# Queries, keys and values of a transformer layer made in an earlier stage and kept in DRAM

### What is the reference?

```python
def _attn(x, ln_g, ln_b, Wq, bq, Wk, bk, Wv, bv):      # B, T, D = 16, 512, 128; H = 16
    mu, var = mean(x), var(x)
    xn = (x - mu) * rsqrt(var + 1e-5) * ln_g + ln_b
    q = (xn @ Wq + bq).reshape(B, T, H, D // H)
    k = (xn @ Wk + bk).reshape(B, T, H, D // H)
    v = (xn @ Wv + bv).reshape(B, T, H, D // H)
    attn = einsum('bnhd,bmhd->bnmh', q, k) / sqrt(D // H)
    return einsum('bnmh,bmhd->bnhd', softmax(attn, axis=2), v).reshape(B, T, D)

def _expert(x, w1, w2, w3):                             # 256 hidden features
    return (silu(x @ w1.T) * (x @ w3.T)) @ w2.T

xn = layernorm(x)
return x + _attn(xn, ...) + (sum of the 2 shared experts of xn) + (top 2 of 8 routed experts of xn, weighted)
```

### What does the change do?

- In `shared_block` TensorE multiplies the transposed tokens by the three weight matrices in plain fp32, batch by batch, two rounds behind the shared experts. VectorE first scales the tokens by the second norm's factor, kept as a row in DRAM and loaded over all partitions. Gain and bias of the norm are folded into weights and biases. ScalarE empties the bank, and three DMAs store queries, keys and values in DRAM. The bias of the values goes into the output of the shared experts.
- Beside the first routed tiles GpSimd splits queries and keys of batch 0, and DMAs build its stacks.
- Attention loads queries, keys and values from DRAM; its transposes and projections, and ScalarE's evictions of them, are gone. GpSimd still splits, and ScalarE still places the values. Its loop goes over six batches at a time instead of two.
- To make room, the rings of gates and products have 4 places instead of 8, and tiles that attention no longer reads live only as long as routing and the shared stage. The shared stage has no loop any more.

```diff
+        def scale_tokens(dve, m):
+            dve.wait_ge(scale_loaded, m * 16 + 16)
+            if m:
+                dve.wait_ge(made_filled, 3 * m)
+            dve.tensor_tensor(zT[:, :], xnT[:, m, :], scale_of[:, :], ALU.mult).then_inc(z_ready, 1)
+        def project(pe, m, i):
...
+            else:
+                pe.wait_ge(made_read, 3 * m + i)
+            if KINDS[i] == "v":
+                for t in range(NB):
+                    mm = pe.matmul(ps_made[:, t * P:(t + 1) * P], zT[:, t * P:(t + 1) * P], wp[:, i, :],
+                                   start=True, stop=True)
+            else:
+                mm = pe.matmul(ps_made[:, :], wp[:, i, :], zT[:, :], start=True, stop=True)
+            mm.then_inc(made_filled, 1)
+        def read_made(act, m, i):
+            act.wait_ge(made_filled, 3 * m + i + 1)
...
+            if KINDS[i] == "q":
+                op = act.activation(dst, ps_made[:, :], ACT.Identity, bias=bias[:, 0:1], scale=SCALE)
...
+            op.then_inc(made_read, 1)
         def while_tensor(pe, n, u):
...
+            m = n - AFTER
+            if 0 <= m < B and u < len(KINDS):
+                project(pe, m, u)
         def while_sync(sp, n):
...
+                for i, dst in enumerate((q_dram[m], k_dram[m], v_dram[m].rearrange("p n d -> p (n d)"))):
+                    sp.dma_start(dst, made[:, m % 2, i, :]).then_inc(made_stored[m % 2], 16)
 def routed_block
+    def while_sync(sp, n):
...
+        if 0 <= n - 4 < GROUPS:
+            stacks["load_stacks"](sp, 0, 0, n - 4)
+    def while_pool(pool, n):
...
+        elif n == 1:
+            stacks["split_q"](pool, 0, 0)
+        elif n == 2:
+            stacks["split_k"](pool, 0, 0)
 def attention_block
-        EXTRA = {(0, 6): "vt", (1, 6): "xa", (2, 6): "q", (3, 1): "k", (3, 6): "v"}
+        TURN = 6
+        PLACE_AT = (1, 13)
-                elif kind == "vt":
-                    pe.wait_ge(t_freed, prep_unit("v", n)[0] + 1)
-                    t_free(unit)
-                    turn_blocks(ps_t[:, at, :], vT[:, :].rearrange("p (n q) -> p n q", q=P)).then_inc(t_filled, 1)
-                else:
-                    w = "qkv".index(kind)
-                    pe.wait_ge(xa_lo_ready, n + 1)
-                    t_free(unit)
-                    pe.matmul(ps_t[:, at, :], wp_hi[:, w, :], xaT_hi[:, :], start=True, stop=False)
-                    pe.matmul(ps_t[:, at, :], wp_hi[:, w, :], xaT_lo[:, :], start=False, stop=False)
-                    pe.matmul(ps_t[:, at, :], wp_lo[:, w, :], xaT_hi[:, :], start=False, stop=True).then_inc(t_filled, 1)
+            pool.memset(v_one[:, :, :, :, 0:PAIR_ROWS], 0.0).then_inc(v_ones, 1)
+            pool.memset(v_one[:, :, :, :, 2 * PAIR_ROWS:3 * PAIR_ROWS], 0.0).then_inc(v_ones, 1)
+            pool.memset(v_one[:, :, :, :, 2 * PAIR_ROWS - 1:2 * PAIR_ROWS], 1.0).then_inc(v_ones, 1)
```

More of the change, by code:

```diff
@@ L104, in prenorm_attention_moe @@
             shared_block(nc, for_routing, picker)
[L105 to L115, removed]
+        stacks = stack_room(nc, outer, env)
@@ new lines, in prenorm_attention_moe, with stack_room, sb, sem @@
+        routed_block(nc, env, stacks)
+        attention_block(nc, env, stacks)
+def stack_room(nc, ctx, env):
+    q_dram, k_dram, ones = (env[k] for k in ("q_dram", "k_dram", "ones"))
+    T, DH, GROUPS = (env[k] for k in ("T", "DH", "GROUPS"))
+    def sb(name, shape, dt=F32):
+        return ctx.enter_context(nc.sbuf_tensor(name, shape, dt))
+    def sem(name):
+        return ctx.enter_context(nc.semaphore(name))
+    q_terms = sb("q_terms", [P, 2, TERMS, T], F32R)
+    k_terms = sb("k_terms", [P, 2, TERMS, T], F32R)
+    q_stack = sb("q_stack", [P, GROUPS, T], F32R)
+    k_stack = sb("k_stack", [P, GROUPS, T], F32R)
+    q_in = sb("q_in", [P, T])
+    k_in = sb("k_in", [P, T])
+    q_loaded = sem("q_loaded")
+    k_loaded = sem("k_loaded")
+    terms_set = sem("terms_set")
+    hi_terms = sem("hi_terms")
+    lo_terms = sem("lo_terms")
+    stacks_loaded = [sem(f"stacks_loaded{g}") for g in range(GROUPS)]
+    def twice(v):
+        return v.rearrange("p (o t) -> p o t", o=1).broadcast_to([P, 2, T])
+    def load_queries_keys(sp, n):
+        for src, dst, loaded in ((q_dram, q_in, q_loaded), (k_dram, k_in, k_loaded)):
+            rows = src[n] if isinstance(n, int) else src[bass.ds(n, 1)].rearrange("o p t -> (o p) t")
+            sp.dma_start(dst[:, :], rows).then_inc(loaded, 16)
+    def set_terms(pool):
+        pool.memset(q_terms[:, :, SHIFT_SLOT, :].bitcast(F32), 0.0).then_inc(terms_set, 1)
+        pool.memset(k_terms[:, :, SHIFT_SLOT, :].bitcast(F32), 1.0).then_inc(terms_set, 1)
+    def split_q(pool, n, par):
+        pool.wait_ge(q_loaded, n * 16 + 16)
+        pool.tensor_tensor(q_terms[:, par, HI_SLOTS_Q[0]:HI_SLOTS_Q[1] + 1, :], twice(q_in[:, :]),
+                           twice(ones[:, 0:1].broadcast_to([P, T])), ALU.mult).then_inc(hi_terms, 1)
+        pool.wait_ge(hi_terms, n * 2 + 1)
+        pool.tensor_tensor(q_terms[:, par, LO_SLOT_Q, :], q_in[:, :],
+                           q_terms[:, par, HI_SLOTS_Q[0], :].bitcast(F32), ALU.subtract).then_inc(lo_terms, 1)
+    def split_k(pool, n, par):
+        pool.wait_ge(k_loaded, n * 16 + 16)
+        pool.tensor_tensor(k_terms[:, par, HI_SLOTS_K[0]:HI_SLOTS_K[1] + 1:2, :], twice(k_in[:, :]),
+                           twice(ones[:, 0:1].broadcast_to([P, T])), ALU.mult).then_inc(hi_terms, 1)
+        pool.wait_ge(hi_terms, n * 2 + 2)
+        pool.tensor_tensor(k_terms[:, par, LO_SLOT_K, :], k_in[:, :],
+                           k_terms[:, par, HI_SLOTS_K[0], :].bitcast(F32), ALU.subtract).then_inc(lo_terms, 1)
+    def load_stacks(sp, n, par, g):
+        sp.wait_ge(lo_terms, n * 2 + 2)
+        rows = GROUP * DH
+        for stack, terms in ((k_stack, k_terms), (q_stack, q_terms)):
+            sp.dma_start(stack[:, g, :].bitcast(F32),
+                         terms[g * rows:(g + 1) * rows, par].bitcast(F32)).then_inc(stacks_loaded[g], 16)
+    return locals()
@@ new lines, in attention_block @@
+def attention_block(nc, env, stacks):
+    out, v_dram = (env[k] for k in ("out", "v_dram"))
+    q_stack, k_stack, lo_terms, stacks_loaded, split_q, split_k, load_queries_keys, load_stacks = (
+        stacks[k] for k in ("q_stack", "k_stack", "lo_terms", "stacks_loaded", "split_q", "split_k",
+                            "load_queries_keys", "load_stacks"))
+    B, T, D, NB, DH, HEADS, GROUPS, ROWS, G_ALL = (
+        env[k] for k in ("B", "T", "D", "NB", "DH", "HEADS", "GROUPS", "ROWS", "G_ALL"))
+    routed_dram, base_dram, ident, picks, slots = (
+        env[k] for k in ("routed_dram", "base_dram", "ident", "picks", "slots"))
@@ L217, in ahead, with t_use @@
             return not fixed(b) or b * GROUPS + g + 2 < G_ALL
[L219 to L244, removed]
+        def t_use(b, r, g, k):
+            return b * PER_T + (g * UNITS + k), (r * PER_T + g * UNITS + k) % BANKS
         def s_slots(b):
@@ L281, in batches @@
             body(1, 1)
[L282 to L286, removed]
+            with hinted_loop(nc, eng, 0, (B - 4) // TURN) as turn:
+                for r in range(2, TURN + 2):
+                    body(turn * TURN + r, r)
+            body(B - 2, B - 2)
+            body(B - 1, B - 1)
         def half(b, par):
@@ L320, in load_shift, with body @@
                              shift[:, par, :].bitcast(F32)).then_inc(shift_loaded, 16)
+            sp.wait_ge(lo_terms, 2)
+            load_queries_keys(sp, 1)
+            load_values(0)
             load_base(0, 0)
-            sp.wait_ge(terms_set, 2)
-            for g in range(GROUPS):
-                load_stacks(0, 0, g)
             load_shift(0, 0, UNITS + 3)
-            def body(b, par):
+            def body(b, r):
+                par = r % 2
                 for g in range(GROUPS):
@@ L337, in body @@
                     if has_next(b):
-                        sp.wait_ge(t_filled, t_base(b) + (t_off(b, g, UNITS - 1) + 1))
-                        load_stacks(b + 1, 1 - par, g)
+                        sp.wait_ge(t_filled, t_use(b, r, g, UNITS - 1)[0] + 1)
+                        load_stacks(sp, b + 1, 1 - par, g)
+                    if g == 0 and prepares(b):
+                        load_queries_keys(sp, b + 2)
+                    if g == 0 and has_next(b):
+                        load_values(b + 1)
             batches(sp, body)
@@ L500, in scores, with scores_turned @@
                           start=True, stop=True, tile_position=(j * ROWS, 0)).then_inc(s_filled, 1)
-            def scores_turned(b, g, k):
+            def scores_turned(b, r, g, k):
                 m, j = k // GROUP, k % GROUP
-                off = t_off(b, g, k)
-                t_free(t_base(b) + off)
+                unit, at = t_use(b, r, g, k)
+                t_free(unit)
                 rows = slice(j * ROWS, (j + 1) * ROWS)
-                pe.matmul(ps_t[:, t_bank(b, off), :], k_stack[rows, g, m * P:(m + 1) * P], q_stack[rows, g, :],
```

(161 more changed lines are left out.)

284 lines of the change are left out of this document (89 added, 195 removed).

### What does the profiler show before the change?

The page is one execution under the profiler, slowest core; times in us unless marked ns, Lnnn a source line. Parts: engine busy times, 40 slices in busy tenths (PEclk is TensorE's granted clock), DMA queues, the critical chain, the costliest instruction groups (busy, mean ns, idle before and its releaser), DMA issues.

```text
span 1183.3 us, 28091 instructions
## 1 busy us (share of the span) xinstructions
PE 1089.0 (92%) x8392; PEld 606.9 (51%) x8392; DVE 1000.0 (85%) x1931; ACT 876.5 (74%) x1629; POOL 586.1 (50%) x573
## 2 busy tenths in 40 slices
PE   3589999499999966999999999999999999999997
PEld 2367788378888853333444444444444444444333
DVE  7779976278888865999999999999999999999993
ACT  4355666377777742888888888888888888888887
POOL 0477777333333324175374374474474474474722
PEclk9589999699999985899999999999999999999999
DMA  8033453456666623233233333333333332333320
GB/s 236 32 117 131 163 188 102 130 152 187 183 186 185 185 73 71 47 73 81 66 74 73 71 71 71 73 71 69 75 71 68 76 71 65 78 71 63 94 56 25
DMA packets 110475, 117.66 MB, mean 99 GB/s; under 512 B 10832, under 2 KB 76752, under 8 KB 110416
## 3 DMA queue, kind: packets, MB, share of 16 engines
q1 hardware_dynamic: 102224, 100.13, 33.1%
q0 software_dynamic: 8192, 16.79, 4.5%
HBM read 47.68 MB, written 30.93 MB: 66 GB/s over the span
## 4 chain that ended last, share of the span: by engine, by line
PE 49%; DVE 4%; issue 4%; ACT 4%; POOL 1%; DMA 1%; ACTq 0%; POOLq 0%; SPq 0%; DVEq 0%
PE ps_out L521 19%; PE ps_t L508 18%; PE ps_s L499 4%; DVE maxima L695 4%; ACT probs L655 2%; PE ps_t L490 2%; PE ps_t L472 2%; ACT oT L636 1%; PE ps_s L472 1%; PE ps_s L530 1%; PE ps_t L491 1%; PE ps_t L492 1%; POOL routed L371 1%; DMA q_stack<-q_terms 0%; DMA wp_raw<-wqkv_dram 0%
## 5 line engine op out<-in xcount | busy, mean ns | idle before, releaser
L695 DVE TENSOR_REDUCE maxima<-ps_s 128x1 f32<-128x512 f32 x1024 | 633.8, 681 | 51.7 <-PE ps_s L499 45.0
L655 ACT ACTIVATE probs<-ps_t 128x512 f32<-128x512 f32 x1024 | 545.4, 598 | 72.6 <-PE ps_t L508 63.2
L521 PE MATMUL ps_out<-probs,v_one 128*18 128x256 f32 x4096 | 322.4, 387 | 10.2 <-ACT oT L636 8.5
L499 PE MATMUL ps_s<-k_stack,q_stack 32*128 32x512 f32 x1024 | 300.9, 504 | 9.3 <-DMA q_stack<-q_terms 6.6
L508 PE MATMUL ps_t<-q_stack,k_stack 32*128 32x512 f32 x1024 | 299.8, 500 | 1.2 <-ACT probs L655 1.1
L508 PEld LDWEIGHTS ps_t<-q_stack,k_stack 32*128 32x128 f32 x1024 | 124.2, 183 | 205.0 <-ACT probs L655 121.2
L1150 POOL DMA_INDIRECT slots_dram<-xn,slot_in x128 | 134.5, 1051 | 83.1 <-issue 41.2
L499 PEld LDWEIGHTS ps_s<-k_stack,q_stack 32*128 32x128 f32 x1024 | 134.1, 185 | 18.6 <-DVE maxima L695 10.1
L371 POOL DMA_INDIRECT routed<-routed_dram,slot_tile x128 | 122.0, 953 | 37.0 <-issue 35.0
L521 PEld LDWEIGHTS ps_out<-probs,v_one 128*18 128x18 f32 x4096 | 69.2, 96 | 137.8 <-ACT probs L655 88.8
L1488 POOL TENSOR_TENSOR t_w<-t_w_raw,t_w 128x768 fp32r<-128x768 f32 x39 | 72.2, 1851 | 128.7 <-ACT t_w L1584 128.7
(11 more groups left out here) (177 smaller groups left out, 1622.5 us busy)
## 6 DMA issues: line engine op xcount, KB each, us to landing
k_stack<-k_terms SPq DMA_DIRECT2D x64, 256.0 KB, 3.7
q_stack<-q_terms SPq DMA_DIRECT2D x64, 256.0 KB, 4.1
t_w_raw<-experts_dram SPq DMA_DIRECT2D x39, 384.0 KB, 3.2
t_xt<-slots_dram SPq DMA_DIRECT2D x39, 256.0 KB, 3.7
routed_dram<-t_y_out SPq DMA_DIRECT2D x39, 256.0 KB, 3.3
xn<-x_dram SPq DMA_DIRECT2D x16, 256.0 KB, 5.3
s_xt<-xnT SPq DMA_DIRECT2D x16, 256.0 KB, 2.6
s_res<-x_dram SPq DMA_DIRECT2D x16, 256.0 KB, 3.3
```

What stands on the lines that cost most here:

```text
L499: pe.matmul(ps_s[:, at, :], q_stack[rows, g, n * P:(n + 1) * P], k_stack[rows, g, :], start=True, stop=True, tile_position=(j * ROWS, 0)). ...
L521: mm = pe.matmul(ps_out[j * ROWS:j * ROWS + 2 * PAIR_ROWS, cols], v_one[:, par, m, g * GROUP + j, c0:c0 + 2 * PAIR_ROWS], probs[:, m, j, c ...
L655: act.activation(probs[:, m, j, :], ps_t[:, t_bank(b, off), :], ACT.Exp).then_inc(t_freed, 1)
L695: dve.tensor_reduce(maxima[:, par, j * NB + n:j * NB + n + 1], ps_s[:, at, :], AX_X, ALU.max).then_inc(s_freed, 1)
```

### What were the times without the change?

| what | before |
|---|---|
| median of 3 runs | 1183.97 us |
| the profiled execution | 1185.86 us |
| its span | 1183.3 us |
| mean granted TensorE clock | 0.957 |
| TensorE (PE) busy | 1089.0 us, 92% |
| VectorE (DVE) busy | 1000.0 us, 85% |
| ScalarE (ACT) busy | 876.5 us, 74% |
| GpSimd (POOL) busy | 586.1 us, 50% |
| largest shares of the chain of waits | PE ps_out L521 19%, PE ps_t L508 18%, DVE maxima L695 4% |

### What was predicted before the run?

The prediction took TensorE to bound the shared stage and VectorE's maxima to bound attention without preparation. From 1184 us, minus 52, minus 17.5, plus 44, plus 1 gave about 1159 us, between 1146 and 1174.

### Did it help?

Run time went down by 1.4%.

The kernel after takes 1166.93 us (median of 4 runs, 1166.26 to 1170.91) against 1183.72 us before (4 runs, 1183.12 to 1184.31): 16.8 us less, a ratio of 0.9857 with a 95% interval of 0.9837 to 0.9877. That is 1.4%, where the forecast of 1159 us stood for 2.1%. The profiled execution is the one that took 1170.91 us; its span is 1169.1 us.

The account below looks back on a forecast made before the run.

Parts of the forecast that it names:

- Attention, 52 us forecast: In attention's loop and its ends, fourteen preparations of 3.7 us each fall away, VectorE being the limit: minus 52 us.
- The lead, 17.5 us forecast: Ahead of attention's first scores, earlier preparation saves 14 us, and the second batch's preparation between the scores 3 to 4.
- The shared stage, 44 us forecast: In the shared stage TensorE is the limit, so sixteen batches' projections add their full price: plus 44 us.
- the assumed 0.91 us: In the shared stage, an fp32 product of 512 columns was priced at 912 ns, three per batch at 2.8 us.
- The routed experts, 1 us forecast: Beside the routed experts, GpSimd's first splits and eight stack copies add 1 us.
- The way to the other side: Shared stage: fp32 products cost double, 88 us; attention: lower TensorE clock gives back half; about 1200 us; slower had chance 0.08.

### Why was the prediction right, and where its terms were not?

The kernel took 1166.9 us where 1159 was forecast: 16.8 us less than before, where 25 less was forecast. The direction and the range held; a third of the forecast gain did not come.

**The main cause.** Moving the projections was, by itself, an exchange at par: the shared stage grew by 42.3 to 42.9 us, and attention from its second shift on shrank by 42.9 to 43.2 us. The kernel gained because the serial lead of attention fell away, 20.3 us up to the second shift (14.8 to the first scores, 5.5 behind them), of which the routed experts gave back 5.2 to 6.2 us. With batch 0's loading, splitting and stacking put back at the head of attention, the first scores came 12.1 us later there, the routed stage was 5.6 to 6.6 us shorter, and the kernel took 0.9919 of the time before instead of 0.986, some 7 us more. The other 8 us of the lead (its weights, transposes and projections, and the 5.5 us behind the first scores) are read from the traces alone.

**Attention, 52 us forecast, 43 measured: the step that failed.** The forecast took 3.7 us for each of fourteen preparations, from 44.46 us for a batch in the loop with one and 40.74 us without. The second price was read from two groups near the end of the kernel before, in a batch that is written out behind the loop, where VectorE's maxima alone set the pace. In the loop of the kernel after a batch takes 41.3 us, and its chain of waits is TensorE's, with 4.2% of issue. So the twelve batches in the loop gained 3.35 us each. Batches 0 and 1, written out ahead of the loop, gained about 2.2 us each, as they had taken only 43.0 and 42.9 us with their preparation, and the last two batches with the kernel's end took 0.9 to 1.6 us longer. With the whole of attention written out a batch took 40.8 us, so VectorE's maxima are the next limit, as forecast, but only without the loop. That the time from the second shift on then fell by 51.6 us, close to the forecast 52, is in part luck: the end of the loop, which no term held, gave 2.0 us of it, and batches 0 and 1 gave 4.0 where 7.4 was forecast. Batches in the loop of the kernel before took some 1.7 us more than batches 0 and 1, with the same preparation. Whether its loop cost that much too is not shown, as no run wrote that kernel's attention out; if it did, part of the 44.46 us was the loop's price and not the preparation's.

**The lead, 17.5 us forecast, 20.3 measured.** Right in kind; the second batch's preparation between the first scores cost more (5.5 us, not 3 to 4).

**The shared stage, 44 us forecast, 42.9 measured.** The mechanism was right: TensorE was full there, and the added products came at full price. With the projections rounded to fp32r, one pass each, a product of 512 columns cost 0.24 us instead of 0.85, and the stage ended 22.8 us earlier with all evictions and stores kept, so the fp32 passes are the price. That the assumed 0.91 us lay near 0.85 is luck. It was the mean length of one instruction of the router's products, which have 8 output columns and run four side by side; the same row's busy time, 6.6 us for 16 products, would have given 0.41 us.

**The routed experts, 1 us forecast, 5.2 to 6.2 measured: a mis-sized term.** GpSimd's first splits and the stack copies were put at 1 us without a row that prices them. But a split delays the next tile's weights if it lies ahead of them on the same engine, and the stack copies delay the loads of the tokens. Without the copies the stage took 214.6 us, without copies and splits 212.8, with both 218.4 to 219.3.

**The way to the other side did not come.** The rival was that fp32 products cost twice the price and that TensorE gets a lower clock in attention. A product cost 0.85 us, and the granted clock in attention was 1.00 from 510 to 1095 us; it fell at the loop's end (0.87 from 1095 to 1107 us), as it had before.

### What carries over to other kernels?

Moving work from one stage to another where the same engine is full gains only the difference of its two prices; what is worth more is work that stood in a serial lead and now runs beside something. A stage's limit without some work is best read inside the loop that the change acts on: rows from code written out behind it can be faster by more than a per cent (40.74 against 41.3 us here). Before small preparations are put beside a full stage, it is worth asking which of its transfers and splits share their queue and engine. And a price is read from the distance of two starts, and not from the mean length of overlapping instructions.

### What did the runs show of the hardware?

- Writing the loop of attention out made the kernel 8.7 us faster (1160.7 against 1169.4 us): about 0.5 us for each batch in the loop, where the chain of waits went from TensorE with issue to VectorE alone, and some 3 us at the loop's end. Which instructions of the loop cost this is not shown.
- A larger loop body was not free: the kernel before, with six batches in its loop instead of two, lost 3 to 4 us, and the group at the loop's end took 16.1 us instead of 11.6. TensorE had paused for 3.18 us there without a wait that the profile shows, and the granted clock was 0.71 in that group. At the end of the loop of the kernel after, a pause of 2.22 us stood ahead of a clock of 0.50 from 1105 to 1108 us.
- One plain fp32 product of 512 columns cost TensorE 0.85 us at a granted clock of 1.00, one of fp32r parts 0.233 us.
- VectorE's subtraction of two tiles in SBUF took up to 2.10 us beside GpSimd's splits and 0.68 us with GpSimd idle, while a product with one operand in PSUM kept 0.68 us beside them; GpSimd's split took 2.35 us there and 1.90 us at the head of attention.
